# Attention loops written out, the chain of x a slot ahead, and row statistics in other slots

**Profile.** One profiled execution on the slowest core, in us unless ns is written; L12 is line 12 of the kernel. 1 busy time (PEld: TensorE's weight loads), 2 busy tenths in 40 slices (PEclk: granted clock), 3 DMA queues, 4 the chain that ended last, 5 costly groups with the idle time before them and its releaser, 6 DMA issues.

```text
span 1027.0 us, 20952 instructions
## 1 busy us (share of the span) xinstructions
PE 894.9 (87%) x6700; PEld 589.9 (57%) x6724; DVE 761.4 (74%) x2174; ACT 556.3 (54%) x1697; POOL 519.4 (51%) x563
## 2 busy tenths in 40 slices
PE   5789999999989999998999999765688999789894
PEld 4566677677667777676767767533444444333332
DVE  3457769669658768766867866778776888899895
ACT  3245556565545565564655655556286331568672
POOL 4135865874764775774676576425100000085667
PEclk8898999999999999999999999955799999899988
DMA  9200022022013004003102103610445775557865
GB/s 307 83 1 1 2 97 69 2 77 90 2 43 124 1 2 151 16 1 116 53 1 104 63 2 104 225 84 1 132 146 192 249 251 231 185 172 241 294 217 162
DMA packets 48466, 110.11 MB, mean 107 GB/s; under 512 B 7536, under 2 KB 7536, under 8 KB 47856
## 3 DMA queue, kind: packets, MB, share of 16 engines
q1 hardware_dynamic: 48368, 108.82, 31.1%
HBM read 73.67 MB, written 35.13 MB: 106 GB/s over the span
## 4 chain that ended last, share of the span: by engine, by line
POOL 31%; PE 27%; issue 23%; DVE 8%; ACT 6%; DMA 3%; POOLq 1%; SPq 0%; ACTq 0%; DVEq 0%
POOL pT L590 10%; PE banks L672 9%; PE banks L870 8%; POOL probs L599 7%; POOL y_out L648 3%; POOL x_nat L584 3%; POOL x_nat L582 3%; POOL x_res L642 3%; DMA x_res<-x_rows 2%; PE banks L752 2%; PE banks L763 2%; PE banks L782 2%; POOL res L566 1%; PE banks L794 1%; PE banks L898 1%
## 5 line engine op out<-in xcount | busy, mean ns | idle before, releaser
L590 POOL TENSOR_TENSOR pT<-pT,sides_T 128x512 f32<-128x512 f32 x128 | 165.7, 1295 | 184.1 <-ACT pT L951 183.8
L941 ACT ACTIVATE probs<-banks,neg_max 128x128 f32<-128x128 f32 x512 | 181.6, 373 | 40.2 <-DVE neg_max L1197 37.9
L599 POOL TENSOR_TENSOR probs<-probs,recip 128x512 f32<-128x512 f32 x128 | 133.2, 1050 | 84.0 <-DVE recip L1202 83.4
L951 ACT COPY pT<-banks 128x512 f32<-128x512 f32 x128 | 75.1, 587 | 131.5 <-PE banks L763 131.5
L1184 DVE COPY_PREDICATED banks<-below,banks 128x256 f32<-128x256 int32 x256 | 96.7, 424 | 66.7 <-issue 62.1
L898 PE MATMUL banks<-w2T,hq 128*128 128x512 bf16 x502 | 120.7, 393 | 18.4 <-DVE hq L1417 17.6
L870 PE MATMUL banks<-xqT,w1T 128*128 128x512 bf16 x498 | 117.6, 383 | 1.8 <-ACT xqT L974 1.1
L782 PE MATMUL banks<-pT,v 128*32 128x128 f32 x2048 | 86.6, 287 | 24.9 <-DVE pT L1206 24.8
L941 ACT ACTIVATION_READ_ACCUMULATOR probs<-banks,neg_max 128x1 f32 x512 | 107.9, 211 | 0.0
L898 PEld LDWEIGHTS banks<-w2T,hq 128*128 128x128 bf16 x512 | 48.2, 100 | 90.7 <-DVE hq L1417 29.9
L1417 DVE CAST hq<-h 128x512 bf16<-128x512 uint8 x128 | 97.8, 820 | 2.2 <-ACT h L1080 2.2
(11 more groups left out here) (157 smaller groups left out, 1976.9 us busy)
## 6 DMA issues: line engine op xcount, KB each, us to landing
h_groups<-ring SPq DMA_DIRECT2D x14, 768.0 KB, 3.8
c_nat<-in_ctx SPq DMA_DIRECT2D x8, 1024.0 KB, 7.8
x_rows<-res SPq DMA_DIRECT2D x32, 256.0 KB, 2.1
x_in<-x_rows SPq DMA_DIRECT2D x32, 256.0 KB, 4.0
x_res<-x_rows SPq DMA_DIRECT2D x32, 256.0 KB, 3.9
h_groups<-ring SPq DMA_DIRECT2D x14, 512.0 KB, 2.9
x_nat<-in_x SPq DMA_DIRECT2D x8, 768.0 KB, 4.9
res<-in_x SPq DMA_DIRECT2D x24, 256.0 KB, 3.4
```

The lines of the kernel that those rows point to most:

```text
L590: pool.tensor_tensor(pT[:, 2, :].rearrange("p (h q) -> p h q", h=HG), pT[:, 0, :].rearrange("p (h q) -> p h q", h=HG), sides_T[:, 1, :].un ...
L599: pool.tensor_tensor(probs[:, r, :, :], probs[:, r, :, :], recip[:, r, :].unsqueeze(2).to_broadcast([P, HG, P]), ALU.mult).then_inc(probs_ ...
L941: last = act.activation(probs[:, r, h, :], score_bank[h][:, n * 2 * P:n * 2 * P + P], ACT.Exp, scale=-1.0, bias=neg_max[:, r, h:h + 1], ac ...
```

**Starting point.**

| what | value |
| --- | --- |
| median of 3 runs | 1025.18 us (1024.66 to 1030.98) |
| the profiled execution | 1028.68 us, its span 1027.0 us |
| TensorE busy | 894.9 us, 87% of the span |
| VectorE busy | 761.4 us, 74% |
| ScalarE busy | 556.3 us, 54% |
| GpSimd busy | 519.4 us, 51% |
| granted TensorE clock, mean | 0.941 |
| L590, GpSimd's masked pT | 165.7 us busy, 1295 ns each, 183.8 us idle before it for ScalarE's pT |
| L1184, VectorE's band | 96.7 us busy, 424 ns each, 62.1 us idle before it with the cause "issue" |
| instruction queues of the DMA engines | 59 and 39 packets, 1.29 MB |

**Reference program.**

```python
def proj(x, W, b):
    return (x @ W.T + b).reshape(B, S, H, dk).transpose(0, 2, 1, 3)
Q, K, V = proj(query, Wq, bq), proj(key, Wk, bk), proj(value, Wv, bv)
scores = jnp.where(band, einsum('bhqd,bhkd->bhqk', Q, K) * SCALE, NEG)   # -64 <= k - q < 64
attn = softmax(scores)
out = einsum('bhqk,bhkd->bhqd', attn, V) ... @ Wo.T + bo

x = x + xattn(layernorm(x), ctx, ctx)
h = relu(quant_linear(layernorm(x), w1, b1))     # 2048 wide; uint8 activations, int8 weights
x = x + quant_linear(h, w2, b2)                  # scale of activations: maximum over everything
```

**Modification.** The loops over the six middle batches are written out on all engines, so no instruction of the attention part waits on a value held in a register, and no engine jumps. The x and the context of batch b + 2 are loaded in batch b, once X 3 of batch b + 1 is turned; before, those of batch b + 1 were loaded at the start of batch b. The statistics of x are taken in slots 0 and 4 (two tiles in each), the inverse root is refined in slots 5 and 6, and the normalisation is in slots 7 to 10. The statistics of output rows, which stood right behind each O, go to slots 0, 2, 5 and 6 of the next batch; those of output 0 of the last batch follow its attention. The first two loads of w1 go from the start of the last batch to the batch before it.

```diff
--- before.py
+++ after.py
@@ -435,19 +435,8 @@
                              w1[4 * g * P:(4 * g + 4) * P, :].rearrange("(m p) d -> p m d", p=P)).then_inc(w1_in[g], 16)
 
             def batch(b, first, last):
-
-                if not last:
-                    sp.wait_ge(work_ready, before_loop.index(("X", TT - 1)) + 1 if first
-                               else number(ALL, b - 1, ("X", TT - 1)) + 1)
-                    load_x(b + 1)
-                    load_c(b + 1)
-                else:
-
-                    sp.wait_ge(work_ready, number(ALL, b - 1, ("V", TT - 1)) + 1)
-                    load_w1(2)
-                    load_w1(3)
                 if not first:
-                    for t in range(1, TT):
+                    for t in range(TT):
                         store_x1(b - 1, t)
                     for t in range(TT):
                         sp.wait_ge(x1_out[t], b * 16)
@@ -459,12 +448,23 @@
                     load_w1(1)
                     sp.wait_ge(work_ready, number(ALL, b, ("Q", KT - 1), first, last) + 1)
                     sp.dma_start(w2_nat[:, :, :], w2.rearrange("(m p) f -> p m f", p=P)).then_inc(w2_in, 16)
-                store_x1(b, 0)
-
-            batch(0, True, False)
-            with sp.Fori(1, B - 1) as b:
-                batch(b, False, False)
-            batch(B - 1, False, True)
+                elif b + 1 == B - 1:
+
+                    sp.wait_ge(work_ready, number(ALL, b, ("V", TT - 1)) + 1)
+                    load_w1(2)
+                    load_w1(3)
+                else:
+
+                    sp.wait_ge(work_ready, number(ALL, b, ("X", TT - 1), first) + 1)
+                    load_x(b + 2)
+                    load_c(b + 2)
+
+            sp.wait_ge(work_ready, before_loop.index(("X", TT - 1)) + 1)
+            load_x(1)
+            load_c(1)
+            for b in range(B):
+                batch(b, b == 0, b == B - 1)
+            store_x1(B - 1, 0)
 
 
             def load_x1(i, t):
@@ -611,10 +611,10 @@
                     if u % 2 == 0:
                         second_side(b, u)
                     if not last:
-                        if u in (6, 7):
-                            newton(b + 1, u - 6)
-                        if 8 <= u < 8 + TT:
-                            x_norm(u - 8)
+                        if u in (5, 6):
+                            newton(b + 1, u - 5)
+                        if 7 <= u < 7 + TT:
+                            x_norm(u - 7)
                     if UN - TT <= u:
                         add_bias(b, u - (UN - TT))
 
@@ -625,10 +625,8 @@
             pool.wait_ge(small_in, 64)
             normalise(0, 0)
             batch(0, True, False)
-            with pool.Fori(1, B - 1) as b:
-                own.loop(b, 1, 4 * 4 + TT)
+            for b in range(1, B - 1):
                 batch(b, False, False)
-                own.end(B - 2)
             batch(B - 1, False, True)
 
             pool.wait_ge(xmax_ready, 1)
@@ -843,9 +841,8 @@
                             turn_tile(wb, turning_bank, n, w1_bf16, w1_turned, w1_placed)
 
             batch(0, 0, True, False)
-            with pe.Fori(0, B // 2 - 1) as i:
-                batch(i * 2 + 1, 1, False, False)
-                batch(i * 2 + 2, 0, False, False)
+            for b in range(1, B - 1):
+                batch(b, b % 2, False, False)
             batch(B - 1, 1, False, True)
             for n, use in enumerate(ends):
                 if n == RING:
@@ -1010,7 +1007,7 @@
                                 w1_place(n)
 
             batch(0, True, False)
-            with act.Fori(1, B - 1) as b:
+            for b in range(1, B - 1):
                 batch(b, False, False)
             batch(B - 1, False, True)
 
@@ -1259,6 +1256,9 @@
                 dve.tensor_copy(x1_max[:, bass.ds(b * TT, TT)], res_max[:, :])
                 link(dve.tensor_copy(x1_mean_var[:, bass.ds(b * TT, TT), :], res_mv[:, :, :]))
 
+
+            stats_slots = {0: [0], 2: [1], 5: [2], 6: [3]}
+
             def batch(b, parity, first, last):
 
                 def take_from(u, use):
@@ -1279,14 +1279,16 @@
                         take_from(u, use)
                     if u % 2 == 1 and after:
                         reciprocal(*after)
-                    if 2 <= u < 2 + TT and not last:
-                        x_stats(b + 1, u - 2)
+                    if u in (0, 4) and not last:
+                        x_stats(b + 1, u // 2)
+                        x_stats(b + 1, u // 2 + 1)
                     for use in main_uses(u, first, last):
                         if use[0] not in GROUPS:
                             take_from(u, use)
-                    for use in main_uses(u, first, last):
-                        if use[0] == "O":
-                            row_stats(use[1], number(OTHERS, b, use, first, last))
+                    if not first:
+                        for i in stats_slots.get(u, ()):
+                            row_stats(i, number(OTHERS, b, ("O", i), first, last) if i
+                                      else number(OTHERS, b - 1, ("O", 0), b == 1))
                     if last:
                         prepare_w1(u)
                         if u >= UN - 2:
@@ -1295,13 +1297,11 @@
                         keep_stats(b - 1)
 
             batch(0, 0, True, False)
-            with dve.Fori(0, B // 2 - 1) as i:
-                own.loop(i, 0, 2 * (3 + TT + 1 + 2 * KT))
-                batch(i * 2 + 1, 1, False, False)
-                batch(i * 2 + 2, 0, False, False)
-                own.end(B // 2 - 1)
+            for b in range(1, B - 1):
+                batch(b, b % 2, False, False)
             batch(B - 1, 1, False, True)
             attn_low(B - 1, UN - 1)
+            row_stats(0, END_DONE - 1)
             for n, use in enumerate(ends):
                 take(use, None, END_READY + n, work_bank[(END_PLACE + n) % RING], B - 1, 1)
                 row_stats(use[1], END_DONE + n)
```

**Estimate beforehand.** The prediction took TensorE to bound the attention part, busy 75.59 of 79.26 us in a middle batch. Its sum was 1025.2 - 10.6 (loops) - 8.4 (chain of x) = 1006 us, range 998 to 1016.

**Effect.** New time over old: 0.969, so faster.

The kernel after takes 995.95 us (994.13 to 999.33, 4 runs) against 1028.08 us (1024.66 to 1031.20, 4 runs) of the kernel before. The ratio is 0.969, with a 95% interval of 0.964 to 0.974: 32 us less. The profiled execution took 995.8 us, its span is 994.1 us, against 1027.0.

The account below looks back on a forecast made before the run.

Parts of the forecast that it names:

- written-out loops: Middle batches: without TensorE's and VectorE's jumps back, the two long batches lose 5.07 + 5.54 = 10.6 us, all on the path.
- the chain of x: Seven batches: normalised x a slot ahead ends TensorE's 2.2 us of waits a batch; counted 1.2 us net, 8.4 us.
- the jumps of ScalarE and GpSimd cost a batch nothing: Middle batches: these two engines' loops jump in every batch, and the normal 79.26 us show no price for it.
- part will come back elsewhere: GpSimd's backlog moves into slots 5 to 8, VectorE gets more statistics in slot 0; 2.2 us becomes 1.2 us a batch.
- The cap: TensorE's waits for normalised x, 2.2 us in each of seven batches, taken as the most to gain: 15 us.
- What was given nothing: Moved loads, stores and statistics of the last output: no wait of TensorE on them, so no gain counted.
- The strongest way to slower: Fetching written-out code stalls each of six middle batches 5.3 us, 32 us in all: 1040 us; slower had chance 0.05.

**Why the time fell by 32 us and not by 19.**

The prediction said 1006 us (998 to 1016) from 1025.2, as the sum of two terms: 10.6 us for written-out loops and 8.4 us for the chain of x. Measured were 995.95 against 1028.08 us, ratio 0.969 (0.964 to 0.974). The direction and both mechanisms were right; the second term was too small by a factor of nearly three.

**The main cause: x is ready before TensorE turns it.** The chain of x a slot ahead shortens a middle batch by 3.24 us, from 79.24 us (loops written out, old chain) to 76.00 us (loops written out, new chain, row statistics in their old places). Seven batches have such a chain: 7 x 3.24 = 23 us. The times agree: those two kernels take 1021.19 and 997.50 us, 23.7 us apart. What counts in it is GpSimd's part: with only that put back by a slot, a batch took 79.12 us again, and the kernel 1018.6 us in its one run. That kernel kept the early loads and the moved row statistics, so they are not the cause. In it TensorE's other waits are the same as in the kernel after, and measured from start to start the turnings of x lose 3.1 us a batch, nearly all of the 3.2 us difference. The seventh chain, in batch 0, shows in the same two kernels: both reach the third turning of probabilities at 69.8 us, and the third addition of the output bias at 135.39 and at 132.34 us, 3.05 us apart.

**The loops, 10.6 us predicted.** Written out alone, they took the two long batches (84.33 and 84.80 us) to the 79.24 us of the others, which is the predicted 10.6 us of the trace, and the kernel from 1030.64 to 1021.19 us, 9.4 us, ratio 0.992 (0.989 to 0.994). Only the two backward jumps of TensorE and VectorE had a price; the two engines jump at the same point, and no run tells their shares apart. That the jumps of ScalarE and GpSimd cost a batch nothing was right too: it took 79.26 us with them and takes 79.24 without.

**The chain of x, 8.4 us predicted: the step that failed.** The prediction read TensorE's waits for x_nat, 2.2 us a batch, set 7 x 2.2 = 15 us as the most that could be had, and then took it down to 1.2 us a batch, "part will come back elsewhere", for GpSimd's backlog in earlier slots and more statistics on VectorE in slot 0. Both moves were wrong, by about 7 us each:

- Nothing came back. TensorE's other waits in a batch went from 0.9 + 0.6 us to 0.6 + 0.4 us, and part of that came with the loops written out alone (0.8 + 0.4 us). GpSimd is busy 53.2 of 79.3 us, and its work only moved one slot; in the kernel after, TensorE waits for GpSimd nowhere in the middle batches. VectorE had room for the two statistics of x and the row statistics in slot 0 (58.8 of 75.9 us busy). This guess cost 7 x (2.2 - 1.2) = 7 us of the sum and had no row behind it.
- 2.2 us was no upper bound. From the turning of the probabilities to that of x, TensorE takes 0.49 us undelayed, and took 1.41, 1.22, 0.49 and 1.55 us in the four slots, 2.7 us too much, where the waits add up to 2.2: a wait is counted from the end of the record before it, and an undelayed turning of x starts 0.17 us before that end. The page "Perfetto Trace Analysis" of the Trainium skill, section "Tensor Engine Instruction (MATMUL, LD_WEIGHTS)", says that TensorE's end times are computed from the instruction's size and not observed; the overlap of 0.17 us agrees with that. With the loops written out the old chain costs 1.53, 1.32, 0.49 and 1.64 us in the same four slots, 3.0 us too much, of the 3.24 us that the new chain saved there. The cap was too low by 7 x (3.24 - 2.2) = 7 us.

With the measured terms the sum is 10.6 + 7 x 3.35 = 34 us, or 994 us from 1028.1, against 995.95 measured. The base that the prediction used, 1025.18 us, was the median of three runs; with a fourth it was 1028.08, so part of the distance between 19 and 32 us, 2.9 us, is the base and not the kernel.

**What was given nothing, and is worth nothing.** With the statistics of the output rows put back behind their outputs the kernel took 997.50 us, ratio 0.9686 to the kernel before, against 0.9692 for the whole change; 76.00 against 75.91 us a batch. They are not without effect when the statistics of x are late: with the whole chain of x put back and the row statistics left in their new places a batch took 79.96 us, 0.7 us more than with both in their old ones, and 0.8 us more than with the statistics of x early and only GpSimd's part late (79.12 us). The early loads are in both of the last two kernels, so they alone don't make that difference.

**The strongest way to slower**, a stall in every middle batch from fetching written-out code, didn't happen: all six take 75.9 us, and no matmul of TensorE in them has idle time ahead of it with the cause "issue", as the jump's had.

**What the change didn't do.** The profile of the kernel after reached the third addition of the output bias in batch 0 4.9 us earlier than the one before. About 3 us of that is TensorE's clock: the two profiles are level at 42.1 us, and reach the third turning of probabilities at 72.94 us before and at 69.79 us after. The 64 matmuls recorded first from there took, with one wait of 2.0 us in both, 16.58 us at a granted clock of 0.90 before, and 14.96 us at 1.00 after; the next 109 took 14.28 us at 0.88 and 12.70 us at 1.00. In the four other kernels the third turning started at 72.91, 72.23, 70.69 and 69.75 us. The first instruction that the change moved, VectorE's statistics of x, starts at 60.24 us in the kernel after, when 1.6 us of the difference were there already. Why the clock differs is open. Behind the third turning the two profiles differ by only 1.8 us, less than the 3.05 us of the pair above. The feed-forward part, which wasn't changed, took 305.8 us before, 308.4 after, and 306.4 to 308.9 in the others. These spreads of 3 us have opposite signs here and nearly cancel. What stays open too is how much of a batch's 3.24 us the early chain would save with the old loops: the start-to-start loss was 2.7 us with them and 3.0 us without.

**What to carry to other kernels.**

Where the bounding engine is 95% busy, as here, read its few waits per batch. A change that made the operand ready 3.5 us before its use, against waits of under 1 us, gained their full sum and more. A discount for "it will come back" needs a row that shows which operand would be late next. TensorE's waits as the trace told them were too short here, since each is counted from a modelled end; measure from start to start against an undelayed pair. And compare equal stretches of a loop with each other: the two of six that were longer gave the price of the jumps, 10.6 us by the trace and 9.4 us measured.

**What the runs showed of the hardware.**

- The backward jump that TensorE and VectorE both make behind a body of two batches cost 5.07 and 5.54 us, 3.3 and 3.9 us of it idle time of the scores matmul with no releaser. The rest is TensorE busy for longer, 77.3 us for the work that takes 75.6 otherwise: its granted clock was 1.00 before the idle time, 0.58 in the 4.1 us after the first jump (304.38 to 308.46 us), which is near the lower of its two levels (1.2 of 2.4 GHz), and 1.00 again behind them. TensorE's timeline after that jump (the start in us, then the duration of the merged group):

```profile
304.38 1.61 PE L752 MATMUL banks<-k_group,q_group 32*128 32x256 f32 x16 [3.33 <-issue]
...
305.93 1.11 PE L763 MATMUL banks<-ident,probs 128*128 128x128 f32 x4
```

  The same groups take 1.15 and 0.66 us elsewhere in the batch. The page "Advanced Engine Details and Errata" of the Trainium skill, section "Control Flow Timing", gives about 51 ns for an unconditional branch and about 108 ns for one with a comparison; the idle time here, 3.3 us, is some thirty times the longer of the two, so the branch alone isn't what the loop cost. What the engine does in those 3 us no trace here shows.
- Written out, the attention code of all engines gave TensorE no wait of that kind in the six middle stretches, and they agree to 0.03 us (75.88 to 75.91).
